# Moment matmuls as two 64-row tiles of TensorE instead of one of 128 rows

## The edit

Each moment matmul over 128 rows becomes two over 64 rows, one for the upper and one for the lower half of the partitions; each handles two batches, has 2 x 27 = 54 moving columns, and writes a bank of its own. A bank then holds eight groups' columns from one half, 432 columns as before, and the number of fills and copies stays 64. `x_diag` shrinks to two batches of columns (`bl % TB`), and the host orders the batches to match. A pair of banks is filled together, so a fill waits until both are free; waits for products move to the group that needs them.

```diff
-WIDTH = BL * MC
-PER_BANK = 4
-NB_BANK = PER_BANK * BL
-FILLS = 2 * GB // PER_BANK
+ROW_TILES = 2
+TB = BL // ROW_TILES
+TILE_ROWS = K * TB
+WIDTH = TB * MC
+PER_BANK = 16 // TB
+NB_BANK = PER_BANK * TB
+STEPS = GB // PER_BANK
+FILLS = 2 * STEPS * ROW_TILES
...
-        x_diag = [sb(f"x_diag{slot}", [128, BL, GB, MC]) for slot in range(2)]
+        x_diag = [sb(f"x_diag{slot}", [128, TB, GB, MC]) for slot in range(2)]
...
-            def fill(n, slot, q, half):
+            def fill(t, n, step, half):
                 columns = slice(LL, PAIRS) if half else slice(0, LOW_ROWS)
-                rows = HIGH_ROWS if half else LOW_ROWS
-                for g in range(PER_BANK):
-                    last = nc.tensor.matmul(bank(n)[0:rows, g * WIDTH:(g + 1) * WIDTH],
-                                            prods[slot][:, q * PER_BANK + g, columns],
-                                            x_diag[slot][:, :, q * PER_BANK + g, :], start=True, stop=True)
-                last.then_inc(filled, 1)
+                out_rows = HIGH_ROWS if half else LOW_ROWS
+                for i in range(PER_BANK):
+                    g = step * PER_BANK + i
+                    if half:
+                        for k, (g0, g1) in enumerate(pieces_of(t)):
+                            if g0 == g:
+                                pe.wait_ge(prods_ready, pieces_before(t) + k + 1)
+                    for r in range(ROW_TILES):
+                        rows = slice(TILE_ROWS * r, TILE_ROWS * (r + 1))
+                        last = nc.tensor.matmul(bank(n + r)[0:out_rows, i * WIDTH:(i + 1) * WIDTH],
+                                                prods[t % 2][rows, g, columns], x_diag[t % 2][rows, :, g, :],
+                                                start=True, stop=True)
+                        if i == PER_BANK - 1:
+                            last.then_inc(filled, 1)
...
                     for k in range(2):
-                        n = BLOCK_FILL[t] + 2 * q + k
-                        if n >= BANKS:
-                            pe.wait_ge(kept, n - BANKS + 1)
-                        if TURN_FILL <= n - BANKS < TURN_FILL + TURNS:
-                            pe.wait_ge(coef_lo_ready, n - BANKS - TURN_FILL + 1)
-                        fill(n, t % 2, q, 1 - k)
+                        n = BLOCK_FILL[t] + (2 * step + k) * ROW_TILES
+                        end = n + ROW_TILES - 1
+                        if end >= BANKS:
+                            pe.wait_ge(kept, end - BANKS + 1)
+                        for bank_before in range(n - BANKS, end - BANKS + 1):
+                            if TURN_FILL <= bank_before < TURN_FILL + TURNS:
+                                pe.wait_ge(coef_lo_ready, bank_before - TURN_FILL + 1)
+                        fill(t, n, step, 1 - k)
```

More of the change, by code:

```diff
@@ L250, in load_diag @@
                     rows = slice(K * bl, K * (bl + 1))
-                    sp.dma_start(x_diag[t % 2][rows, bl, g0:g1, :].rearrange("p g m -> p (g m)"),
+                    sp.dma_start(x_diag[t % 2][rows, bl % TB, g0:g1, :].rearrange("p g m -> p (g m)"),
                                  x_cols[rows, (t * GB + g0) * MC:(t * GB + g1) * MC]).then_inc(loaded, 16)
@@ L490, in _ @@
             pe.wait_ge(ones_set, 2)
             def moments_of(t):
[L493 to L497, removed]
+                for step in range(STEPS):
+                    if t == 0 and step == 0:
                         pe.wait_ge(diag_loaded[BLOCKS], 16)
-                    if q == (0 if t else 2):
+                    if step == (0 if t else 1):
@@ L575, in _ @@
             act.dma_start(x_diag[0][:, :, 0:8, :].rearrange("p b g m -> p b (g m)"),
-                          diag_first.rearrange("p (b r) -> p b r", b=BL)).then_inc(diag_loaded[BLOCKS], 16)
+                          diag_first.rearrange("p (b r) -> p b r", b=TB)).then_inc(diag_loaded[BLOCKS], 16)
             act.wait_ge(ones_set, 2)
@@ L585, in keep @@
                 n = BLOCK_FILL[t] + f
-                half, q = 1 - f % 2, f // 2
+                step, half, r = f // (2 * ROW_TILES), 1 - f // ROW_TILES % 2, f % ROW_TILES
                 rows = HIGH_ROWS if half else LOW_ROWS
-                b0 = (t % 4) * (GB * BL) + q * NB_BANK
+                b0 = (t % 4) * (GB * BL) + (step * ROW_TILES + r) * NB_BANK
                 act.wait_ge(filled, n + 1)
@@ L690 @@
     x_cols = np.ones((BL, K, GROUPS, MC), np.float32)
-    x_cols[..., :M] = x.reshape(GROUPS, BL, M, K).transpose(1, 3, 0, 2)
+    grouped = x.reshape(GROUPS // PER_BANK, ROW_TILES, PER_BANK, TB, M, K)
+    x_cols[..., :M] = grouped.transpose(1, 3, 5, 0, 2, 4).reshape(BL, K, GROUPS, M)
     x_ext = x_cols[..., X_FIELDS + [HALF + f for f in X_FIELDS]]
-    diag_first = np.zeros((BL, K, BL, 8, MC), np.float32)
+    diag_first = np.zeros((BL, K, TB, 8, MC), np.float32)
     for bl in range(BL):
-        diag_first[bl, :, bl] = x_cols[bl, :, 0:8]
+        diag_first[bl, :, bl % TB] = x_cols[bl, :, 0:8]
     rows = pair_fields()
```

## What the kernel has to compute

```python
x1 = einsum('bik,bjk,hij->bhk', x, x,  W1) + b1   # x [512,26,32], W1 [128,26,26]
x2 = einsum('bik,bjk,hij->bhk', x1, x, W2) + b2   # W2 [128,128,26]
y  = sum(concat([x1, x2], axis=1), axis=-1)       # [512, 256]
```

## Where the time went without the edit

| | us |
|---|---|
| time, median of 3 runs | 107.92 |
| lowest and highest | 106.12, 108.34 |
| profiled execution, its own time | 106.52 |
| its span in the trace | 104.7 |
| PE busy | 95.1 (91%) |
| PEld (weight loads, overlapping PE) busy | 93.7 (90%) |
| DVE busy | 76.7 (73%) |
| ACT busy | 72.8 (69%) |
| line L485 (moment matmuls), PE busy, 512 instructions | 49.6 |

### Its profile

How to read it: one execution, slowest core, us unless ns; L and a number is a source line. 1 busy time by engine, 2 the same in 40 slices (tenths; PEclk the granted TensorE clock), 3 DMA queues, 4 the chain that set the end, 5 groups by cost and what they waited for, 6 DMA issues and landing times.

```text
span 104.7 us, 2229 instructions
## 1 busy us (share of the span) xinstructions
PE 95.1 (91%) x844; PEld 93.7 (90%) x844; DVE 76.7 (73%) x221; ACT 72.8 (69%) x137; POOL 20.8 (20%) x50
## 2 busy tenths in 40 slices
PE   5888839999999999949599999999999999999990
PEld 5787739999999999949499999999999999999980
DVE  0893199999900999999999996920577968997500
ACT  4125797699999676747766767677997769886211
POOL 7100000110000700029995000000029900000000
PEclk9999999999999999999999999999999999999999
DMA  3999973025000002519978743200009588300011
GB/s 73 306 416 389 313 196 109 0 65 136 0 3 6 0 0 61 142 23 195 135 136 183 143 73 102 71 6 0 0 0 180 70 145 161 120 3 0 0 50 50
DMA packets 6169, 10.63 MB, mean 102 GB/s; under 512 B 1652, under 2 KB 4374, under 8 KB 6062
## 3 DMA queue, kind: packets, MB, share of 16 engines
q1 hardware_dynamic: 4144, 6.33, 25.5%
q0 software_dynamic: 1056, 1.67, 9.0%
q10 hardware_dynamic: 960, 2.51, 6.5%
HBM read 6.98 MB, written 0.52 MB: 72 GB/s over the span
## 4 chain that ended last, share of the span: by engine, by line
PE 76%; DVE 9%; DMA 8%; SPq 3%; issue 1%; ACT 0%
PE ps L485 40%; DMA x_ring<-x_ext 8%; PE ps L559 7%; PE ps L560 7%; PE ps L558 7%; PE ps L519 4%; PE ps L520 4%; PE ps L521 4%; DVE s L414 3%; PE ps L545 3%; DVE prods L346 2%; SPq L251 2%; DVE prods L338 2%; DVE prods L340 1%; SPq L245 1%
## 5 line engine op out<-in xcount | busy, mean ns | idle before, releaser
L485 PE MATMUL ps<-x_diag,prods 128*92 128x108 f32 (+1 forms) x512 | 49.6, 257 | 4.5 <-DVE prods L346 2.0
L485 PEld LDWEIGHTS ps<-x_diag,prods 128*92 128x92 f32 (+1 forms) x512 | 48.9, 164 | 5.2 <-DVE prods L346 3.6
L590 ACT ACTIVATE moments<-ps 105x432 f32<-105x432 f32 x64 | 33.4, 527 | 16.2 <-PE ps L485 16.1
L471 DVE TENSOR_TENSOR value_lo<-moments,value_hi 126x768 fp32r<-126x768 f32 (+3 forms) x20 | 16.2, 848 | 7.6 <-ACT value_hi L631 7.2
L558 PE MATMUL ps<-value_hi,coef_hi 126*128 126x256 f32 (+3 forms) x64 | 18.5, 289 | 0.0
L559 PE MATMUL ps<-value_lo,coef_hi 126*128 126x256 f32 (+3 forms) x64 | 18.1, 283 | 0.0
L631 ACT ACTIVATE value_hi<-moments 126x768 fp32r<-126x768 f32 (+3 forms) x20 | 14.5, 757 | 1.5 <-PE ps L560 1.2
L338 DVE TENSOR_TENSOR prods<-x_ring 128x448 f32<-128x448 f32 (+1 forms) x17 | 10.1, 593 | 6.5 <-DMA x_ring<-x_ext 6.5
L346 DVE TENSOR_TENSOR prods<-x_ring 128x672 f32<-128x672 f32 (+1 forms) x17 | 13.8, 812 | 0.0
L606 ACT ACTIVATE d<-ps 128x352 f32<-128x352 f32 x26 | 12.1, 464 | 0.4
L559 PEld LDWEIGHTS ps<-value_lo,coef_hi 126*128 126x128 f32 (+3 forms) x64 | 12.3, 192 | 0.1
(11 more groups left out here) (59 smaller groups left out, 98.0 us busy)
## 6 DMA issues: line engine op xcount, KB each, us to landing
x_ring<-x_ext SPq DMA_DIRECT2D x7, 288.0 KB, 3.4
x_diag<-x_cols SPq DMA_DIRECT2D x28, 54.0 KB, 2.1
w_raw<-w_t ACTq DMA_DIRECT2D x1, 896.0 KB, 9.8
w_raw<-w_t ACTq DMA_DIRECT2D x1, 768.0 KB, 6.8
out_t<-res SPq DMA_DIRECT2D x4, 128.0 KB, 2.1
x_diag<-diag_first ACTq DMA_DIRECT2D x1, 432.0 KB, 4.8
u_raw<-w_t SPq DMA_DIRECT2D x1, 384.0 KB, 7.7
moments<-moments POOLq DMA_DIRECT2D x1, 364.0 KB, 8.3
```

Of the source, the lines that this page charges most:

```text
L471: nc.vector.tensor_tensor(value_lo[v % RING][0:rows, 0:n, :], values(c, u0, u1), value_hi[v % RING][0:rows, 0:n, :].bitcast(F32), ALU.subtract
L485: last = nc.tensor.matmul(bank(n)[0:rows, g * WIDTH:(g + 1) * WIDTH], prods[slot][:, q * PER_BANK + g, columns], x_diag[slot][:, :, q * PE ...
L590: nc.scalar.activation(moments[t // 4][0:rows, MC * half:MC * (half + 1), b0:b0 + NB_BANK], bank(n)[0:rows, 0:PER_BANK * WIDTH].rearrange( ...
```

## On the chip

Slower: a run takes 5.7% more time than it did.

| | before | after |
|---|---|---|
| median, us | 107.54 (4 runs) | 113.12 (4 runs) |
| lowest and highest, us | 106.12, 108.34 | 112.0, 113.83 |
| profiled execution, its own time, us | 106.52 | 112.0 |
| its span, us | 104.7 | 110.2 |
| mean granted TensorE clock over the span | 1.00 | 0.907 |

The changed kernel is slower: ratio 1.0572, 95% interval 1.0382 to 1.0763.

What follows compares the result with a forecast made beforehand. It took 83 ns weight loads to bound the moment blocks after the change, at 5.3 instead of 6.06 us each. Block 1's 0.75 us plus blocks 4 to 7's 3.0, less 0.3, made about 3.5, giving 104.4 us, 80% range 101 to 117.

Steps and rivals of the forecast that it cites:

- slow issue: Moment blocks: issuing twice the instructions costs 50 ns each, two banks take 1.6 us, time about 110 us; slower overall 0.31.
- slow loads: Moment blocks: loads of the two halves go one after the other, two banks 2.66 us, time about 137 us; slower overall 0.31.
- let block 1 give 0.75 us: Block 1 lies on the chain, so its shorter moment matmuls save 0.75 us.
- set block 0 at nothing: Block 0 waits for data and block 1's products anyway, so its gain does not count.
- The loads side by side: Moment blocks: the two row halves work side by side; two banks take 1.33 us instead of 1.52.
- the step feared most: Moment blocks: two row halves load side by side; if sequential, a block needs 10.6 us, time about 137 us.
- The size of the load: Moment blocks: a weight load occupies its path some 83 ns on average, from about 0.85 ns per column.
- hand-offs: Blocks 4 to 7: some 0.3 us of their 3.0 us gain is lost at hand-offs to products and coef_lo.
- What lies off the path: Blocks 2 and 3 run beneath VectorE's folding, ending at 47.2 us, so their gain only lengthens PE's wait.
- The milder slow form, 50 ns per instruction: Moment blocks: issuing twice the instructions costs 50 ns each; two banks 1.6 us, time about 110 us; slower overall 0.31.

## Afterwards

### Why the prediction was wrong

The forecast was 104.4 us, faster, from loads of the two row halves running side by side: a block (one eighth of the moment matmuls; they are numbered 0 to 7) would take 5.3 instead of 6.06 us. The kernel took 113.12 us against 107.54. That this lies inside the stated range, 101 to 117 us, is luck: its upper part stood for slow issue (about 110 us) or slow loads, and neither was seen.

**Main cause: TensorE's clock.** In the profiled execution TensorE waited 2.1 us in block 0, the granted clock fell to 1.2 GHz at 12 us and, though TensorE was busy without a break from 15.26 us, stayed there through block 1, until the coefficient matmuls that follow it brought it back near 29 us. Block 1 began 0.6 us later and took 10.8 us instead of 6.3, the coefficient matmuls began slowly, and VectorE's folding of the coefficients, which waits for them, ended 6.2 us later; after a second dip of the clock at the transposes, blocks 4 to 7 began 7.3 us later. With zero matmuls in the early waits block 1 took 5.76 us, and the kernel took 106.75 us against 106.64 for the kernel before (medians of all executions). Seven of its 11 executions took 104.95 to 107.11 us; the other four took 109.4 to 109.8, and the trace of one shows block 0 begun at half clock and the later dip. So with block 1 at full clock the loss is gone in most executions, and the fastest are about 1% faster than the kernel before (ratio 0.9896, 0.985 to 0.9942; the two with a mean clock of 1.00 took 104.95 and 106.01 us). Only one execution of the changed kernel has a trace, and it shows the fall after the wait; without the warm-up matmuls at the start, the tiled stream ran blocks 0 and 1 at half clock from its first matmul, and the time was much the same (113.56 us).

**Why the old form didn't pay this.** With a wait of 2.8 us put into the kernel before, the clock fell too, but was back by 16 us; block 1 ended 1.6 us later, not 5, and the median was 107.91 us against 106.64. Even without that wait, 5 of 19 executions of the kernel before had a mean clock of 0.984 and took 108.0 to 108.41 us, so it too pays for dips, but some 1.5 to 2 us against 106.5 (the median of the other 14). Begun at half clock, without warm-up, the old form was at full clock from about 10 us on (ratio 0.9994); the tiled one ran both blocks at half clock (21.66 us). With each matmul cut into two of 54 columns over all 128 rows, without warm-up, blocks 0 and 1 stayed at half clock for 42 us (one execution), so the 64 rows are not what matters. What the tiled and that form share is 54 streamed columns per weight load, and that the load sets the pace: at full clock a bank's time grows with the weight columns (1.30 us for 92, 1.49 for 105 in the form with 128 rows), where the old form took 0.76 us for either. Which of the two, the pace or the column count, keeps the clock down was not separated. Once at full clock, the tiled stream stayed there for 22.5 us (blocks 4 to 7); in a run with zero matmuls ahead of the transposes too, the clock fell as blocks 4 to 7 began and they stayed at half clock for 41 of their 42.0 us. The Trainium skill, "TensorE: Matmul & The Clock Gate", What's actually happening, says that the throttled clock is the default and that activity releases it. The old form's stream agrees (loads from 294 to 169 ns after a cold start); the tiled stream, 41 us of PE busy at a granted clock of 0.50, did not release it.

**The step that failed.** The forecast took every duration from a trace at full clock and let block 1 give 0.75 us. It never asked whether the new stream would keep the clock at full, although it itself said that the loads would now be the limit and the columns stream for 48 of 83 ns. Block 1 lost 4.5 us instead. It also set block 0 at nothing, because it waits for data anyway; but the wait there grew from 0.52 to 2.1 us, and the clock fell after it.

**The loads side by side: right.** This was the step feared most. Sequential loads over the full array take 1.30 and 1.49 us for one PSUM bank (16 loads); tiled, two banks (32 loads) take 1.31 and 1.48 us. The Trainium skill, "TensorEngine Tiling (Array Packing)", Key Properties, says that different tiles can load weights and multiply in parallel; the trace agrees for the loads, at 41 ns per load (1.31 us / 32) where one alone needs 81 (1.30 us / 16).

**The size of the load: a little low.** The forecast read 83 ns from the slope of load durations, 1.33 us for two banks; measured are 82 ns (92 columns) and 92.5 ns (105), 1.395 us on average. The Trainium skill, "TensorE: Matmul & The Clock Gate", LDWEIGHTS (loading the stationary operand), gives columns / 1.2 in ns, an estimate of 77 and 88 ns; the runs are 5 ns above it. Blocks 4 to 7 gave 2.0 us where 2.7 (3.0 less hand-offs, which no row had priced) was forecast.

**What lies off the path: right for the chain, but not free.** The forecast said that a gain in blocks 2 and 3 would only lengthen TensorE's wait for the folding. They ended at about 51.4 us, and the wait was 2.2 us instead of 1.4. It was followed by the second dip of the clock (0.50 from 53 to 56 us, the transposes of the coefficients at 5.0 us of PE time instead of 3.7), and blocks 4 to 7 began another 1.1 us later than the folding's delay explains. In the run that filled this wait with zero matmuls the transposes took 3.7 us at full clock.

**The milder slow form, 50 ns per instruction: not seen.** Two banks' 32 pairs come at 41 ns each with 92 weight columns and at 46 ns with 105, so the load sets the time and not a fixed cost; the forecast had the 50 ns from no row.

What stays open: why a wait of 2.1 us was followed by a fall of the clock in this profile and one of 2.0 us ahead of block 1 was not in the kernel before; the fall differs between executions of one kernel (with zero matmuls in the early waits and ahead of the transposes, four executions took 126.89, 128.65, 106.0 and 126.64 us, the third at a mean clock of 1.0). That blocks 4 to 7 kept the clock without any aid was seen, not explained.

### What to carry to other kernels

Before cutting a matmul's streamed columns, see what will set TensorE's pace afterwards: here streams of 54 columns paced by their weight loads, tiled or not, ran 41 and 42 us at half clock, where the stream of 108 columns, paced by them, came back within about 5 us, so every wait of TensorE ahead of the tiled stream became a risk of several microseconds. Row tiles do load side by side, but with 92 to 105 weight columns and 54 streamed ones the gain at full clock was 8% of the stage (2.79 us against 3.03), not a half. A wait that costs nothing on the chain still counts if the clock falls in it: read the granted clock stage by stage beside the idle time.

### What the runs showed of the hardware that was not expected

- TensorE at 100% busy for 41 us without its clock rising (0.50 from 54 to 95 us; 500 tiled matmul instructions in the trace); 2.4 GHz came back after 97 us, in another stream.
- The clock record reads 1.00 until the first change: without warm-up the kernel before shows 1.00 while its loads last 294 ns, against 169 ns later. Durations tell the level there, not the record.
- The nine warm-up matmuls are worth nothing to the kernel before (ratio 0.9994 without them).
